# One own-key matmul per sequence for four heads, V stored whole, and reordered loads in a four-layer residual kernel

## The chip, the core and the metric

The kernel runs on one core of one Trainium2 chip. The metric is device time in microseconds (us) of one execution. Engines are called PE (TensorE), DVE (VectorE), ACT (ScalarE), POOL (GpSimd) and SP (the engine that issues most transfers).

## What is computed

The input `x` has 32 sequences of 32 tokens with 512 features. Four layers are added to it one after the other: attention with a paged cache, a gated feed-forward layer with adapters per sequence, a linear layer with adapters, and a linear layer with routed adapters. The diff touches the first layer and the loading of the second layer's adapters. Attention, cut to what matters:

```python
q, k, v = x @ Wq.T, x @ Wk.T, x @ Wv.T          # 32 query heads, 8 key heads of 128
q, k = rope(rmsnorm(q) * wq), rope(rmsnorm(k) * wk)
kc = k_cache[block_table]                       # 512 cached keys of each sequence, 16 pages
vc = v_cache[block_table]
keys = concat([kc, k]); vals = concat([vc, v])  # 512 + 32 own ones
scores = q @ keys.T * SCALE                     # four query heads share a key head
scores = where(valid, scores, -1e30)            # cached keys beyond the length are masked
x = x + (softmax(scores) @ vals) @ Wo.T
```

## The kernel before

**Projections.** 96 passes, each the product of one tile of 128 tokens (`TILES` is 8) with one block of 512 columns of Wq, Wk or Wv. `BLOCK_ORDER` is the order of the twelve blocks; blocks numbered 5 are V, and they come first and last, so passes 0 to 7 and 88 to 95 are V. An operand is split into a high part of type fp32r (a reduced form that PE multiplies faster) and a low part, and a pass is 12 matmuls (`project`, L652, L653 and L656). ACT makes high parts, DVE low parts (`split_xt`, `split_w`). Passes of Q and K are normed, turned by rope, transposed on PE (`turn`), copied into `stage` and stored to `q_d` and `k_d`. Passes of V are read by ACT (`v_hi`) and DVE (`v_lo`), in two buffers each, and both parts are stored to `v_d`. Between the passes DVE prepares the rope tables (`reduce_angle`, `rope_tables`). The PSUM bank of a pass is free for the fifth pass after it once its result is read.

**Attention.** Work goes by halves of the heads: 4 key heads and 16 query heads. A unit is one sequence in one half, 64 units in all (number `u`). A pair is one key head of a unit with its four query heads, so 4 pairs a unit and 256 in all (number `n`). For a pair PE does `scores(n + 2)` (L682, L683), the output product of an earlier tile (`output`, L724 to L726, one of 16 heads per pair, beginning with pair 16), `values(n)` and `turn_probs(n + 1)`. DVE masks the scores and takes the row minimum (L1178), ACT takes the exponentials (L962), DVE scales them by the reciprocal of their sum (L1184, L1186), PE transposes four blocks of 128 keys (L693), ACT copies them to `pT` (L969), and PE multiplies them with the cached values (L710, four fp32 matmuls, each two instructions in the trace).

**Own keys.** The 32 own keys of a pair are held three times side by side (L1187), so that high, low and high part of V meet high, high and low part of the probabilities: one transpose of 96 columns (L696), a cast on ACT (L970), a low part on DVE (`split_own`, L1194), and one fp32r matmul over 96 rows (L713) that closes the sum in `o_ps`. Each pair's output is then cast by ACT (`read_o`, L978) and split by DVE (`split_o`, L1202).

**Order.** Every engine's order is written out by hand, with semaphores between them. SP stores, then gathers the key pages into three buffers and fetches the adapters `b_gu` for the next layer (32 transfers, L550) behind the last gather. POOL loads queries, gathers cached values by row number (L1505) and loads the own values (`vown`, three transfers, L1510), two units ahead. PE starts when `ident` has landed:

```python
pe.wait_ge(ident_in, 16)
for i in range(PASSES):
    project(i)
```

## Time and profile before

| | us |
|---|---|
| median of three timed runs | 1556.18 |
| lowest, highest | 1553.42, 1559.29 |
| the profiled execution, its own time | 1548.4 |
| its span, first to last instruction | 1546.6 |

The profile shows one execution. It tells for each engine how long it was busy, what each instruction worked on, and what released an engine that had waited. Ends of matmuls are modelled, so a matmul's price is read from one start to the next, not from its duration. A row ending in brackets gives the idle time ahead of it and who ended that.

### The profile page before, as it was taken

How to read it: one execution, taken by the hardware profiler on the slowest of the kernel's cores; microseconds unless marked ns; L12 is line 12 of the kernel's file. 1: busy time of each engine (PE TensorE's matmuls, PEld its weight loads, DVE VectorE, ACT ScalarE, POOL GpSimd, SP SyncE). 2: the span in 40 equal slices, each digit the busy share in tenths (PEclk: the TensorE clock that was granted, in tenths of full speed). 3: DMA queues.
4: the chain of work that ended last, by engine and by line, in shares of the span. 5: the costliest groups of instructions: out<-in, count | busy, mean ns of one | idle time of the engine just before them, and what ended most of it. 6: DMA issues, size and time to landing. Idle time of an engine off the chain costs nothing.

```text
span 1546.6 us, 28402 instructions
## 1 busy us (share of the span) xinstructions
PE 1497.3 (97%) x8256; PEld 1240.9 (80%) x8256; DVE 938.3 (61%) x2538; ACT 692.5 (45%) x1942; POOL 597.2 (39%) x689
## 2 busy tenths in 40 slices
PE   6999999978999999999999999999888999999999
PEld 4788888867999999999999999999777888764564
DVE  5888888838877777777797777777633211111122
ACT  4577777636655555555565555555422111100010
POOL 0477777725544444444444444444401000000000
PEclk9999999999999999999999999999989999999999
DMA  6334344587767777777797777777885423300001
GB/s 252 130 110 137 110 137 131 165 320 233 207 209 211 211 212 210 210 212 214 237 285 212 208 208 211 210 211 212 198 192 169 119 82 109 109 11 0 0 1 54
DMA packets 273566, 257.48 MB, mean 166 GB/s; under 512 B 37666, under 2 KB 236962, under 8 KB 269986
## 3 DMA queue, kind: packets, MB, share of 16 engines
q1 hardware_dynamic: 239682, 150.79, 33.7%
q0 software_dynamic: 31744, 96.50, 20.9%
q10 hardware_dynamic: 2016, 8.64, 1.5%
q8 instruction: 64, 1.05, 0.3%
q14 instruction: 60, 0.49, 0.1%
HBM read 218.71 MB, written 31.46 MB: 162 GB/s over the span
## 4 chain that ended last, share of the span: by engine, by line
PE 89%; DVE 4%; DMA 3%; issue 1%; SPq 1%; ACT 1%; POOL 0%; ACTq 0%; DVEq 0%
PE o_ps L710 14%; PE sc L683 7%; PE pt_ps L693 7%; PE sc L682 7%; PE bank L832 5%; PE mm L656 5%; PE mm L652 5%; PE mm L653 5%; PE out_ps L725 4%; PE out_ps L726 4%; PE out_ps L724 4%; PE bank L788 3%; PE bank L784 3%; PE bank L792 3%; PE bank L798 2%; PE tn L666 2%
## 5 line engine op out<-in xcount | busy, mean ns | idle before, releaser
L1505 POOL DMA_INDIRECT vc<-in_vcache,vrow x256 | 251.6, 983 | 404.4 <-PE o_ps L713 345.3
L962 ACT ACTIVATE probs<-probs,rows 128x544 f32<-128x544 f32 x256 | 191.8, 749 | 370.9 <-DVE rows L1178 365.5
L710 PEld LDWEIGHTS o_ps<-pT,vc 128*128 128x128 f32 x2048 | 268.2, 192 | 46.9 <-ACT pT L969 15.1
L710 PE MATMUL o_ps<-pT,vc 128*128 128x128 f32 x2048 | 273.4, 277 | 16.9 <-DMA vown<-v_d 9.3
L1178 DVE CUSTOM_DVE_ANT_0 probs<-sc,mask 128x544 f32<-128x544 f32 x256 | 185.4, 724 | 9.6 <-PE sc L683 1.9
L652 PE MATMUL mm<-w_hi,xt_lo 128*128 128x512 f32 x384 | 160.9, 419 | 15.2 <-DMA ident<-in_const 12.2
L683 PE MATMUL sc<-kc,q 128*128 128x288 f32 x512 | 168.0, 410 | 0.0
L693 PE MATMUL pt_ps<-ident,probs 128*128 128x128 f32 x1024 | 161.3, 280 | 0.0
L1484 POOL TENSOR_TENSOR rstd<-var,halfs 128x4 f32<-128x4 f32 x80 | 117.9, 1473 | 112.4 <-DVE var L1138 112.4
L682 PE MATMUL sc<-kc,q 128*128 128x256 f32 x512 | 156.0, 387 | 4.1 <-DVE rows L1178 4.1
L656 PE MATMUL mm<-w_lo,xt_hi 128*128 128x512 f32 x384 | 153.3, 399 | 2.0 <-DVE w_lo L1119 2.0
L653 PE MATMUL mm<-w_hi,xt_hi 128*128 128x512 f32 x384 | 152.6, 397 | 0.0
L724 PE MATMUL out_ps<-wo_hi,oT_lo 128*128 128x512 f32 x256 | 152.4, 595 | 0.0
L969 ACT COPY pT<-pt_ps 128x512 f32<-128x512 f32 x256 | 150.2, 587 | 3.1 <-PE own_ps L696 3.1
L1184 DVE RECIPROCAL rows<-rows 128x1 f32<-128x1 f32 x256 | 41.8, 163 | 175.6 <-ACT probs L962 175.6
L1186 DVE TENSOR_SCALAR probs<-probs,rows 128x512 f32<-128x512 f32 x256 | 134.0, 523 | 9.0
L683 PEld LDWEIGHTS sc<-kc,q 128*128 128x128 f32 x512 | 98.4, 192 | 13.6
L693 PEld LDWEIGHTS pt_ps<-ident,probs 128*128 128x128 f32 x1024 | 108.7, 142 | 0.1
L1510 POOL DMA_DIRECT2D vown<-v_d x192 | 107.0, 571 | 0.1
L725 PE MATMUL out_ps<-wo_hi,oT_hi 128*128 128x512 f32 x256 | 101.4, 396 | 0.0
L726 PE MATMUL out_ps<-wo_lo,oT_hi 128*128 128x512 f32 x256 | 100.8, 394 | 0.0
L652 PEld LDWEIGHTS mm<-w_hi,xt_lo 128*128 128x128 f32 x384 | 73.9, 193 | 29.3 <-DMA ident<-in_const 12.2
(145 smaller groups left out, 2629.7 us busy)
## 6 DMA issues: line engine op xcount, KB each, us to landing
kc<-in_kcache SPq DMA_DIRECT2D x1024, 64.0 KB
q_d<-stage SPq DMA_DIRECT2D x64, 256.0 KB, 2.4
q<-q_d POOLq DMA_DIRECT2D x64, 256.0 KB
vown<-v_d POOLq DMA_DIRECT2D x192, 64.0 KB, 3.3
w_raw<-in_wqkv SPq DMA_DIRECT2D x11, 1024.0 KB, 5.8
wo_raw<-in_wo ACTq DMA_DIRECT2D x8, 1024.0 KB, 8.3
w_f<-in_w_gu SPq DMA_DIRECT2D x11, 512.0 KB, 3.8
b_gu<-in_b_gu SPq DMA_DIRECT2D x32, 172.0 KB, 16.5
```

Of the source, the lines that this page charges most:

```text
L652: nc.tensor.matmul(mm[:, b], xt_lo[:, tile, k], w_hi[:, blk % 2, k], start=(k == 0), stop=False)
L653: nc.tensor.matmul(mm[:, b], xt_hi[:, tile, k], w_hi[:, blk % 2, k], start=False, stop=False)
L656: last = nc.tensor.matmul(mm[:, b], xt_hi[:, tile, k], w_lo[:, blk % 2, k], start=False, stop=(k == KT - 1))
L682: nc.tensor.matmul(sc[:, SC0:512], q[:, u % 2, g, :], keys[:, 0:NPP // 2, cols], start=True, stop=True)
L683: nc.tensor.matmul(sc[:, 512:SC0 + KEYS], q[:, u % 2, g, :], keys[:, NPP // 2:NPP + 1, cols], start=True, stop=True).then_inc(scored, 1)
L693: nc.tensor.transpose(pt_ps[:, c * P:(c + 1) * P], probs[:, n % 2, c * P:(c + 1) * P], ident[:])
L710: nc.tensor.matmul(o_ps[:, n % 2, 0:P], vc[u % 2][:, c, D * g:D * g + D], pT[:, n % 2, c * P:(c + 1) * P], start=(c == 0), stop=False)
L724: nc.tensor.matmul(out_ps[:, b], oT_lo[:, b, h, :], wo_hi[:, h], start=(h == 0), stop=False)
L725: nc.tensor.matmul(out_ps[:, b], oT_hi[:, b, h, :], wo_hi[:, h], start=False, stop=False)
L962: nc.scalar.activation(probs[:, n % 2, 0:KEYS], probs[:, n % 2, 0:KEYS], ACT.Exp, bias=minv[:, n % 2:n % 2 + 1], scale=-1.0, accum_out=psu ...
L1178: nc.vector.tensor_tensor_reduce(out=probs[:, n % 2, 0:KEYS], in0=sc[:, SC0:SC0 + KEYS], in1=mask[:], scale=-SCALE, scalar=BIG, op0=ALU.ad ...
L1505: nc.gpsimd.indirect_dma_start(out=vc[u % 2][:, i, :], out_offset=None, in_=t["vcache"], in_offset=bass.IndirectOffsetOnAxis(ap=vrow[:, u, ...
```

## The change

- Own keys: DVE scales the own probabilities of the four pairs of a unit into four column blocks of `own_probs`. In the last pair of the unit PE transposes them once, DVE multiplies the result with the constant `diag` (a block-diagonal pattern of ones) into `own_diag` of four blocks (`place_own`), and PE multiplies that with the unit's own values `vown` in one fp32 matmul of 512 columns. It closes the sums of all four pairs, which now stand in one PSUM bank, two banks for the units in turn.
- V is kept unsplit: ACT copies a V pass into `stage`, which Q, K and V now share with four buffers. It is stored in four transfers, one per sequence; `vown` is loaded with one transfer, ahead of the gather. DVE no longer reads V passes.
- ACT casts and DVE splits the output once per unit (`read_o`, `split_o`), and the output product runs one pair later (`OUT_LAG`).
- Start: ACT issues the first four weight transfers; PE does three matmuls on zeros and doesn't wait for `ident` until the first `turn`; an exponential of one column is put behind the cosine on ACT.
- SP fetches the adapters `b_gu` between the gathers of 24 units of the second half, eight adapters in six units.

The diff, cut to its core (indentation shortened):

```diff
@@ -78,18 +79,17 @@
+    c[:, C_DIAG:C_DIAG + HKH * P] = row[:, None] // S == np.arange(HKH * P)[None, :] // P
...
-OWN_ROWS = 3 * S
...
-Q_STAGES = 3
-V_STAGES = 2
+STAGES = 4
...
@@ -109,14 +109,16 @@
-def stored(half, stage):
-    return 16 * len(range(stage, ROPED * (half + 1) // HALVES, Q_STAGES))
-def values_stored(half, stage):
-    return 32 * len(range(stage, VALUES * (half + 1) // HALVES, V_STAGES))
+READS = sorted(range(PASSES), key=lambda i: (i if is_v(i) else i + READ_LAG, is_v(i)))
+def stores_before(e):
+    return sum(SEQ_PER_TILE if is_v(i) else 1 for i in READS[e % STAGES:e:STAGES])
+def stored(half, j):
+    return 16 * sum(SEQ_PER_TILE if is_v(i) else 1 for i in range(PASSES * (half + 1) // HALVES)
+            if READS.index(i) % STAGES == j)
...
@@ -128,6 +130,9 @@
 def wo_split_slot(half, h):
...
+OUT_LAG = PAIRS + 1
...
@@ -167,10 +172,12 @@
-vown = sb(att, "vown", [P, 2, HKH, D], F32R)
-probs = sb(att, "probs", [P, 2, KEYS + OWN_ROWS])
+vown = sb(att, "vown", [P, 2, D])
+probs = sb(att, "probs", [P, 2, KEYS])
...
-pown = sb(att, "pown", [P, 2, P], F32R)
+own_probs = sb(att, "own_probs", [P, HKH * S])
+own_diag = sb(att, "own_diag", [P, HKH, P])
+diag = sb(att, "diag", [P, HKH, P])
...
@@ -436,20 +443,19 @@
     def store_turned(i):
...
-        r = roped_before(i)
+        e = READS.index(i)
...
-        sp.wait_ge(turn_read, r + 1)
-        sp.dma_start(to.rearrange("b d c -> d b c"), stage[:, r % Q_STAGES]).then_inc(q_stored[r % Q_STAGES], 16)
+        sp.wait_ge(turn_read, roped_before(i) + 1)
+        sp.dma_start(to.rearrange("b d c -> d b c"), stage[:, e % STAGES]).then_inc(stage_stored[e % STAGES], 16)
...
     def store_values(i):
...
-        j = values_before(i)
-        toks = slice(P * (i % TILES), P * (i % TILES + 1))
-        sp.wait_ge(v_hi_made, j + 1)
-        sp.dma_start(v_d[half, 0, toks, :], v_hi[:, j % V_STAGES].bitcast(F32)).then_inc(v_stored[j % V_STAGES], 16)
-        sp.wait_ge(v_lo_made, j + 1)
-        sp.dma_start(v_d[half, 1, toks, :], v_lo[:, j % V_STAGES].bitcast(F32)).then_inc(v_stored[j % V_STAGES], 16)
+        e = READS.index(i)
+        sp.wait_ge(v_read, values_before(i) + 1)
+        for b in range(SEQ_PER_TILE):
+            sp.dma_start(v_d[half, SEQ_PER_TILE * (i % TILES) + b].rearrange("g t d -> t g d"),
+                         stage[S * b:S * b + S, e % STAGES]).then_inc(stage_stored[e % STAGES], 16)
...
@@ -481,18 +487,17 @@
-    half, n = BLOCK_ORDER[0]
...
-    for k in range(KT):
-        sp.dma_start(w_raw[:, 0, k], t["wqkv"][half, n, :, k]).then_inc(w0_in[k], 16)
...
-    sp.dma_start(ident[:], t["const"][:, C_IDENT:C_IDENT + P]).then_inc(ident_in, 16)
...
+    sp.dma_start(ident[:], t["const"][:, C_IDENT:C_IDENT + P]).then_inc(ident_in, 16)
...
+    sp.dma_start(diag[:], t["const"][:, C_DIAG:C_DIAG + HKH * P].rearrange("p (g c) -> p g c", g=HKH)
+                 ).then_inc(diag_in, 16)
...
@@ -523,15 +528,19 @@
-    for j in range(Q_STAGES):
-        sp.wait_ge(q_stored[j], stored(1, j))
+    for j in range(STAGES):
+        sp.wait_ge(stage_stored[j], stored(1, j))
...
-    with sp.Fori(0, (B - lead) // K_BUFS) as i:
-        for j in range(K_BUFS):
-            gather(K_BUFS * i + lead + j, 1, j)
-    for b in range(B - (B - lead) % K_BUFS, B):
+    with sp.Fori(0, GROUPS) as g:
+        found = adapters(g * SEQ_PER_GROUP, SEQ_PER_GROUP, 15)
+        for j in range(2 * K_BUFS):
+            gather(2 * K_BUFS * g + lead + j, 1, j % K_BUFS)
+            for m in range(SEQ_PER_GROUP * j // (2 * K_BUFS), SEQ_PER_GROUP * (j + 1) // (2 * K_BUFS)):
+                sp.dma_start(b_gu[RANK * m:RANK * m + RANK, bass.ds(g, 1)].rearrange("p o w f -> p (o w f)"),
+                             t["b_gu"][bass.ds(found[m], 1)].rearrange("o p c -> (o p) c")).then_inc(bgu_in, 16)
+    for b in range(lead + 2 * K_BUFS * GROUPS, B):
...
@@ -684,41 +690,46 @@
     def turn_probs(n):
+        u, g = divmod(n, HKH)
...
-        if n == 0:
-            pe.wait_ge(v_lo_made, values_before(PASSES - MM_BANKS + 2) + 1)
-        else:
+        if n > 0:
...
-            nc.tensor.transpose(pt_ps[:, c * P:(c + 1) * P], probs[:, n % 2, c * P:(c + 1) * P], ident[:])
-        if n > 0:
-            pe.wait_ge(own_lo_made, n)
-        nc.tensor.transpose(own_ps[0:OWN_ROWS, 0:P],
-                            probs[:, n % 2, KEYS:KEYS + OWN_ROWS], ident[:]).then_inc(probs_turned, 1)
+            last = nc.tensor.transpose(pt_ps[:, c * P:(c + 1) * P], probs[:, n % 2, c * P:(c + 1) * P], ident[:])
+        last.then_inc(probs_turned, 1)
+        if g == HKH - 1:
+            pe.wait_ge(own_normed, n + 1)
+            if u == 0:
+                pe.wait_ge(v_read, VALUES)
+            else:
+                pe.wait_ge(own_made, u)
+            nc.tensor.transpose(own_ps[:, 0:P], own_probs[:], ident[:]).then_inc(own_turned, 1)
...
     def values(n):
...
-            pe.wait_ge(v_lo_made, VALUES)
-        elif n > 1:
-            pe.wait_ge(o_free, n - 1)
+            pe.wait_ge(v_read, VALUES)
+        elif g == 0 and u >= 2:
+            pe.wait_ge(o_free, u - 1)
...
-            pe.wait_ge(vown_in[u % 2], 16 * 3 * (u // 2 + 1))
...
-            nc.tensor.matmul(o_ps[:, n % 2, 0:P], vc[u % 2][:, c, D * g:D * g + D],
-                             pT[:, n % 2, c * P:(c + 1) * P], start=(c == 0), stop=False)
-        pe.wait_ge(own_lo_made, n + 1)
-        nc.tensor.matmul(o_ps[:, n % 2, 0:P], vown[0:OWN_ROWS, u % 2, g, :], pown[0:OWN_ROWS, n % 2, :],
-                         start=False, stop=True).then_inc(pv_done, 1)
+            last = nc.tensor.matmul(o_ps[:, u % 2, g * P:(g + 1) * P], vc[u % 2][:, c, D * g:D * g + D],
+                                    pT[:, n % 2, c * P:(c + 1) * P], start=(g == 0 and c == 0), stop=False)
+        last.then_inc(pv_done, 1)
+        if g == HKH - 1:
+            pe.wait_ge(own_made, u + 1)
+            pe.wait_ge(vown_in[u % 2], 16 * (u // 2 + 1))
+            nc.tensor.matmul(o_ps[:, u % 2], vown[:, u % 2], own_diag[:].rearrange("p g c -> p (g c)"),
+                             start=False, stop=True).then_inc(unit_done, 1)
...
     def output(s, h):
...
-        if h % REP == 0:
-            pe.wait_ge(o_free, PAIRS * (s + 1) - HKH + h // REP + 1)
+        if h == 0:
+            pe.wait_ge(o_free, SEQ_PER_TILE * (s + 1))
...
@@ -726,7 +737,9 @@
-    pe.wait_ge(ident_in, 16)
+    pe.wait_ge(warm, 1)
+    for _ in range(3):
+        nc.tensor.matmul(tn[:, 0], qn[:, 0, 0:P], qn[:, 0], start=True, stop=True)
...
@@ -737,13 +750,13 @@
-        if n >= PAIRS:
-            output(n // PAIRS - 1, n % PAIRS)
+        if n >= OUT_LAG:
+            output((n - OUT_LAG) // PAIRS, (n - OUT_LAG) % PAIRS)
...
-    for h in range(HQH):
-        output(STEPS - 1, h)
+    for j in range(ALL_PAIRS - OUT_LAG, ALL_PAIRS):
+        output(j // PAIRS, j % PAIRS)
...
@@ -950,11 +964,11 @@
     def read_values(i):
-        j = values_before(i)
+        e = READS.index(i)
...
-        if j >= V_STAGES:
-            act.wait_ge(v_stored[j % V_STAGES], 32 * (j // V_STAGES))
-        nc.scalar.copy(v_hi[:, j % V_STAGES], mm[:, i % MM_BANKS]).then_inc(v_hi_made, 1)
+        if e >= STAGES:
+            act.wait_ge(stage_stored[e % STAGES], 16 * stores_before(e))
+        nc.scalar.copy(stage[:, e % STAGES].rearrange("p b c -> p (b c)"), mm[:, i % MM_BANKS]).then_inc(v_read, 1)
...
@@ -967,24 +981,20 @@
-        nc.scalar.copy(pown[0:OWN_ROWS, n % 2], own_ps[0:OWN_ROWS, 0:P]).then_inc(own_hi_made, 1)
-    def read_o(n):
-        s, k = divmod(n, PAIRS)
-        b, g = divmod(k, HKH)
-        act.wait_ge(pv_done, n + 1)
-        if k == 0 and s >= 2:
+    def read_o(u):
+        s, b = divmod(u, SEQ_PER_TILE)
+        act.wait_ge(unit_done, u + 1)
+        if b == 0 and s >= 2:
...
-        nc.scalar.copy(oT_hi[:, s % 2, REP * g:REP * g + REP, S * b:S * b + S],
-                       o_ps[:, n % 2, 0:P].rearrange("p (h t) -> p h t", h=REP)).then_inc(o_hi_made, 1)
+        nc.scalar.copy(oT_hi[:, s % 2, :, S * b:S * b + S],
+                       o_ps[:, u % 2].rearrange("p (h t) -> p h t", h=HQH)).then_inc(o_hi_made, 1)
...
     def load_wo(half, j):
...
-            for r in range(Q_STAGES):
-                act.wait_ge(q_stored[r], stored(1, r))
-            for r in range(V_STAGES):
-                act.wait_ge(v_stored[r], values_stored(1, r))
+            for e in range(STAGES):
+                act.wait_ge(stage_stored[e], stored(1, e))
...
@@ -993,6 +1003,9 @@
+    half, n = BLOCK_ORDER[0]
+    for k in range(KT):
+        act.dma_start(w_raw[:, 0, k], t["wqkv"][half, n, :, k]).then_inc(w0_in[k], 16)
...
@@ -1022,14 +1035,15 @@
+            nc.scalar.activation(minv[:, 0:1], trig[:, 0:1], ACT.Exp)
...
-        if n > 0:
-            read_o(n - 1)
...
+        if n % HKH == 0 and n > 0:
+            read_o(n // HKH - 1)
...
@@ -1183,23 +1189,28 @@
-        nc.vector.tensor_scalar(probs[:, n % 2, 0:L], probs[:, n % 2, 0:L], rinv[:, n % 2:n % 2 + 1], None, ALU.mult)
-        nc.vector.tensor_scalar(probs[:, n % 2, KEYS:KEYS + OWN_ROWS].rearrange("p (j t) -> p j t", j=3),
-                                probs[:, n % 2, L:KEYS].unsqueeze(1).to_broadcast([P, 3, S]),
-                                rinv[:, n % 2:n % 2 + 1], None, ALU.mult).then_inc(normed, 1)
-    def split_own(n):
-        dve.wait_ge(own_hi_made, n + 1)
-        lows = slice(2 * S, 3 * S)
-        nc.vector.tensor_tensor(pown[lows, n % 2], own_ps[lows, 0:P], pown[lows, n % 2].bitcast(F32),
-                                ALU.subtract).then_inc(own_lo_made, 1)
-    def split_o(n):
-        s, k = divmod(n, PAIRS)
-        b, g = divmod(k, HKH)
-        dve.wait_ge(o_hi_made, n + 1)
-        heads = (slice(None), s % 2, slice(REP * g, REP * g + REP), slice(S * b, S * b + S))
-        nc.vector.tensor_tensor(oT_lo[heads], o_ps[:, n % 2, 0:P].rearrange("p (h t) -> p h t", h=REP),
+        nc.vector.tensor_scalar(probs[:, n % 2, 0:L], probs[:, n % 2, 0:L], rinv[:, n % 2:n % 2 + 1], None,
+                                ALU.mult).then_inc(normed, 1)
+        u, g = divmod(n, HKH)
+        if g == 0 and u >= 1:
+            dve.wait_ge(own_turned, u)
+        nc.vector.tensor_scalar(own_probs[:, S * g:S * g + S], probs[:, n % 2, L:KEYS],
+                                rinv[:, n % 2:n % 2 + 1], None, ALU.mult).then_inc(own_normed, 1)
+    def place_own(u):
+        dve.wait_ge(own_turned, u + 1)
+        if u == 0:
+            dve.wait_ge(diag_in, 16)
+        else:
+            dve.wait_ge(unit_done, u)
+        nc.vector.tensor_tensor(own_diag[:], own_ps[:, 0:P].unsqueeze(1).to_broadcast([P, HKH, P]), diag[:],
+                                ALU.mult).then_inc(own_made, 1)
+    def split_o(u):
+        s, b = divmod(u, SEQ_PER_TILE)
+        dve.wait_ge(o_hi_made, u + 1)
+        heads = (slice(None), s % 2, slice(None), slice(S * b, S * b + S))
+        nc.vector.tensor_tensor(oT_lo[heads], o_ps[:, u % 2].rearrange("p (h t) -> p h t", h=HQH),
...
@@ -1285,6 +1295,7 @@
+            dve.wait_ge(block_done, 1)
...
@@ -1303,9 +1314,8 @@
-        if n > 0:
-            split_o(n - 1)
-        split_own(n)
+        if n % HKH == HKH - 1:
+            place_own(n // HKH)
...
@@ -1315,9 +1325,11 @@
-        if n % PAIRS == 0 and n >= 2 * PAIRS:
+        if n % HKH == 0 and n > 0:
+            split_o(n // HKH - 1)
+        if n % PAIRS == 1 and n >= 2 * PAIRS:
...
-    split_o(ALL_PAIRS - 1)
+    split_o(UNITS - 1)
...
@@ -1500,21 +1512,17 @@
-            pool.wait_ge(pv_done, HKH * (u - 1))
+            pool.wait_ge(unit_done, u - 1)
+        pool.dma_start(vown[:, u % 2], v_d[half, b].rearrange("g t d -> (g t) d")).then_inc(vown_in[u % 2], 16)
...
-        for j, part in enumerate((0, 1, 0)):
-            pool.dma_start(vown[S * j:S * j + S, u % 2].rearrange("p g d -> p (g d)").bitcast(F32),
-                           v_d[half, part, S * b:S * b + S, :]).then_inc(vown_in[u % 2], 16)
...
     def wait_for_stores(half):
-        for j in range(Q_STAGES):
-            pool.wait_ge(q_stored[j], stored(half, j))
-        for j in range(V_STAGES):
-            pool.wait_ge(v_stored[j], values_stored(half, j))
+        for j in range(STAGES):
+            pool.wait_ge(stage_stored[j], stored(half, j))
```

## Rows read from the trace of the kernel before

**Rows 1.** The page: busy us of each engine, share of the span, instructions.
```profile
PE 1497.3 (97%) x8256; PEld 1240.9 (80%) x8256; DVE 938.3 (61%) x2538; ACT 692.5 (45%) x1942; POOL 597.2 (39%) x689
```

**Rows 2.** Waits of PE: total us, times, longest us.
```profile
PE mm L652 <- DMA ident<-in_const: 12.2, 1, 12.2
PE o_ps L710 <- DMA vown<-v_d: 9.3, 2, 4.7
```

**Rows 3.** Windows: busy us of the engines, PE clock, DMA share, GB/s.
```profile
12.20:46.00 33.80, 28.78 (x107) 22.48 (x107) 25.06 (x47) 11.79 (x20) 0.00 (x0) 0.95 0.58 226
780.00:795.00 15.00, 15.00 (x104) 13.70 (x103) 13.86 (x40) 9.85 (x28) 8.62 (x13) 1.00 1.00 306
```

**Rows 4.** Timeline of the start: start us, us, engine, line, operation, [idle before].
```profile
3.59 1.28 ACT L913 ACT_TABLE_LOAD   x1 [3.59 <-issue]
...
9.36 0.62 ACT L921 CAST w_hi<-w_raw 128x512 fp32r<-128x512 f32 x1 [0.54 <-DMA w_raw<-in_wqkv]
...
12.19 0.80 PE L652 MATMUL mm<-w_hi,xt_lo 128*128 128x512 f32 x1 [12.19 <-DMA ident<-in_const]
...
17.11 0.39 PE L652 MATMUL mm<-w_hi,xt_lo 128*128 128x512 f32 x1
...
27.76 0.39 PE L656 MATMUL mm<-w_lo,xt_hi 128*128 128x512 f32 x1
...
37.47 0.68 DVE L1127 TENSOR_TENSOR v_lo<-mm,v_hi 128x512 fp32r<-128x512 f32 x1
38.07 0.68 DVE L1119 TENSOR_TENSOR w_lo<-w_raw,w_hi 128x512 fp32r<-128x512 f32 x1
...
46.01 0.50 PE L656 MATMUL mm<-w_lo,xt_hi 128*128 128x512 f32 x1 [1.99 <-DVE w_lo L1119]
```

**Rows 5.** Timeline between the projections and attention, ACT and PE.
```profile
321.49 0.59 ACT L957 CAST v_hi<-mm 128x512 fp32r<-128x512 f32 x1 [6.57 <-DMA v_d<-v_lo]
...
323.49 0.91 PE L682 MATMUL sc<-kc,q 128*128 128x256 f32 x2 [4.11 <-DVE rows L1178]
...
338.47 0.75 ACT L962 ACTIVATE probs<-probs,rows 128x544 f32<-128x544 f32 x1 [5.34 <-issue]
```

**Rows 6.** Timeline of one pair before the output matmuls begin, DVE.
```profile
355.85 0.30 DVE L1187 TENSOR_SCALAR probs<-probs,rows 128x96 f32<-128x96 f32 x1
...
356.07 0.28 DVE L1202 TENSOR_TENSOR oT_lo<-o_ps,oT_hi 128x128 fp32r<-128x128 f32 x1
...
356.71 0.72 DVE L1178 CUSTOM_DVE_ANT_0 probs<-sc,mask 128x544 f32<-128x544 f32 x1
...
358.35 0.16 DVE L1184 RECIPROCAL rows<-rows 128x1 f32<-128x1 f32 x1 [0.91 <-ACT probs L962]
...
358.95 0.31 DVE L1187 TENSOR_SCALAR probs<-probs,rows 128x96 f32<-128x96 f32 x1
```

**Rows 7.** Timeline of one pair with its output matmuls, PE.
```profile
599.63 0.60 PE L682 MATMUL sc<-kc,q 128*128 128x256 f32 x2
...
602.06 0.31 PE L713 MATMUL o_ps<-pown,vown 96*128 96x128 f32 x1
602.20 0.62 PE L693 MATMUL pt_ps<-ident,probs 128*128 128x128 f32 x4
...
602.77 0.60 PE L682 MATMUL sc<-kc,q 128*128 128x256 f32 x2
```

**Rows 8.** Timeline of the down projection, fp32 matmuls, PE.
```profile
1368.50 9.61 PE L832 MATMUL bank<-act_t,w_d 128*128 128x512 f32 x22
1377.95 1.03 PE L836 MATMUL bank<-low,a_gu 128*128 128x256 f32 x4
```

**Rows 9.** Timeline of the last units, the SP queue and PE.
```profile
1105.07 20.80 SPq L550 DMA_DIRECT2D b_gu<-in_b_gu  x32
...
1121.20 2.04 PE L710 MATMUL o_ps<-pT,vc 128*128 128x128 f32 x8 [4.69 <-DMA vown<-v_d]
...
1126.72 1.05 PE L710 MATMUL o_ps<-pT,vc 128*128 128x128 f32 x8
```

58 lines of the change are left out of this document (25 added, 33 removed).

## Prediction

> **What bounds the kernel now.** I read the page first: its engine line says that TensorE (PE) is busy 1497 of 1546.6 us [rows 1]. So time can only come from PE's work or from its 49 us of idle time, and everything another engine saves counts only where PE waits for it. The list of PE's waits comes next: one wait of 12.2 us for the identity matrix at the start, two of 4.7 us for `vown` [rows 2]. The windows show where the DMA engines are full [rows 3]. Then I read the timeline in the five places that the diff touches: the first eight passes [rows 4], the change from projections to attention [rows 5], a pair before the output matmuls begin [rows 6], a pair with them [rows 7], and the last units [rows 9]. The reader should see three regimes. From pair 16 on PE runs without a gap, 3.14 us a pair (602.77 - 599.63). In the first 16 pairs a loop through VectorE (DVE) and ScalarE (ACT) sets 3.10 us a pair. And a handful of stalls each cost twice, once as idle time and once as matmuls at the lower clock behind them.
>
> **The own keys on PE.** Per pair the change removes the 96-row transpose (L696) and the own-key matmul (L713). Five transposes start at 602.20 and the next pair at 602.77: 0.114 us each [rows 7]. For L713 there are two readings. By starts, 602.06 to 602.20, it is 0.14. By closing the cycle it is less. In a stretch of fp32 alone, 22 instructions of 512 columns take 9.45 us [rows 8], 0.430 each; I let shorter ones cost in proportion to their columns. A pair holds 2x256 and 2x288 columns of scores (0.913), eight of 128 for the values (0.859), three fp32r matmuls of 512 at 0.227 (47 steps in 10.65 us, [rows 4]; 0.680) and 0.570 of transposes. That is 3.022, which leaves 0.12. Removed per unit of four pairs: 4 x (0.12 to 0.14 + 0.114) = 0.94 to 1.02. Added per unit: one transpose (0.114) and one fp32 matmul of 512 columns, which is two instructions, 0.859: 0.97. The net is -0.05 to +0.03 us a unit. Over 64 units with a margin for order effects that is -5 to +5 us; I take 0. Four heads at once save nothing on PE, because three quarters of `own_diag` are zeros that are streamed all the same.
>
> The 128-column fp32r matmul costs 0.12 to 0.14 us here, where a quarter of a 512-column one would be 0.057 [rows 4, 7]. The Trainium skill ("FP8 and Floating Point Precision", TensorE Precision Notes) says that true fp32 takes four passes through the array, against the one pass of its reduced form. The row of fp32 agrees (0.859 is 3.8 times 0.227); taken strictly, the removed matmul would be one pass of 128 columns, and the sum would come out 18 us higher, which is rival (b).
>
> **The first 16 pairs.** The DVE and ACT loop of one pair is [rows 6]: own-key scaling at 355.85, `split_o` at 356.07, `split_own` until 356.71, masking and exps until 358.35, reciprocal and scaling until 358.95. That closes 3.10 us. The change takes out `split_o` and `split_own` per pair (0.64) and shrinks 0.22 to about 0.15 (32 columns for 96): 2.39. Per unit `place_own` comes in ahead of the masking, a 512-column operation, and those step at 0.60 (37.47 to 38.07, [rows 4]). The loop is then 4 x 2.39 + 0.60 = 10.2 us a unit; PE's own work without outputs is 4 x (3.14 - 0.68) = 9.8. So 2.54 a pair; `split_o` of a whole unit sits behind the masking, beside the exps (0.75, [rows 5]), and costs nothing while it stays under that. Fifteen steps of 0.55 give 8; two of DVE's slots are crowded by `split_wo`, and transfers are now asked for faster, so I take 7. Bounds: 1 if the loads set the pace, 9. One more pair without output (`OUT_LAG`) only moves 0.68 us of PE to the end.
>
> **From pair 17 on.** The loop (2.54) is far under PE's 3.14, so DVE's savings are worth nothing. The new wait is PE's for `own_made`. The own probabilities are turned at the end of the iteration before; PE then has scores, output and values ahead of it, 0.91 + 0.68 + 0.86 = 2.45 us. DVE needs at most the rest of `norm_probs` (0.5) and 0.7 for `place_own`. I count 1.2 us of slack and nothing lost. Queued behind it on DVE is the masking, which has as much slack.
>
> **The start.** PE waits until 12.19 for `ident`, although the casts it needs come earlier; the last of the four weight casts starts at 9.36 [rows 4]. The change drops that wait, and it puts four weight transfers on ACT's queue, whose six issues now keep the first table load until 3.59: 0.48 each, so ACT starts 1.9 us later, its first cast at 6.8 and the fifth done by 9.9, DVE with the fourth weight at about 10.6. The three warm-up matmuls (six instructions, about 0.86 each at the lower clock) fit before 8. Pass 0 took 4.92 us, most of it at the lower of the two clocks (1.2 GHz), and 17.11 becomes 11 (at 2.4 GHz) to 13.3. What is late next is DVE: it stands between PE and the low half of the next weights, for which PE waited until 46.01, the last matmul of pass 8. DVE was busy for 25.1 of the 33.8 us up to there [rows 3]; without `v_lo` (8 x 0.6) that is 20.3, so it can't be done before 32.5. PE from 13.3 on needs seven passes of 2.72 and eleven matmuls, until 34.9. Neither runs without waiting for the other; I take 37. With a little for slow matmuls behind the stall: 9.5 us, bounds 5 and 12.
>
> **Projections to attention.** ACT's read of a V pass waited 6.57 us for a store of `v_lo`, DVE's masking stood behind it and PE waited 4.11 [rows 5]. DVE no longer reads V, so this wait goes: 4.1 plus slow matmuls behind it. But SP now issues four stores a pass instead of two, beside two gathers, and ACT's `load_wo` still waits for the last store before it can reach the exps of 338.47. The wait moves there. I take 1.5 us, bounds -1 and 4.
>
> **The adapter fetches.** 32 of them, 172 KB each, are issued in a row from 1105.07 on, 20.8 us, and the last two units' V arrives late: PE idles 4.69 us before 1121.20, and the iteration to 1126.72 takes 5.5 for 3.14 at the lower clock [rows 9]. That is 7.1 us, and it happens twice (together 9.3 idle, [rows 2]), 14.5 in all with the second, whose matmuls stay slow a little longer. The change spreads the fetches over 24 units: 1.3 a unit, some 0.9 us of SP's 12.5. Gain 14.5; bounds 5 and 15.5, since a late transfer can turn up elsewhere. In the drain, output (15, 0) now waits for the whole last unit's `split_o`, with one output as cover: 0.8 lost.
>
> **Sum.** 9.5 + 1.5 + 7 + 0 + 14.5 - 0.8 = 31.7. The profiled execution took 1548.4 us (span 1546.6), 7.8 below the median of the three timed runs, 1556.2, so I take the difference from the median: 1524.5, rounded to 1525 us. The bounds of the terms, not all at one end, give 1512 to 1540 for this case.
>
> **Rivals.** (a) The V transfers are late elsewhere. At 780 the second half of Wo is loaded and the DMA engines are already 100% busy [rows 3]; the fetches of the first group fall just there. For it: no room. Against it: `vown` is now a third of its bytes, and PE had no wait there. Two stalls like the old ones return 14.5: 1540. (b) The own-key step is dearer, L713 costing only what a quarter of a 512-column one does, 0.057: 64 x 4 x 0.07 = 18 us, so 1543. Against it: the closed cycle. (c) The start gives little, because the clock falls in the gap behind the warm-up and DVE's reductions set the pace as before: 1531. (d) Slower: `place_own` lands late in every unit. DVE takes it behind `norm_probs`, which waits for the exps; PE's own matmul, then the next transposes, wait for it. Beyond my slack of 1.2 us each further 0.1 costs 6.4 us; from 0.5 on (32 us) the gain is gone, and at 1 us late it is 1525 + 64 = 1589. For it: DVE order is strict, and there is one `own_ps`. Against it: DVE idles 0.91 us before the reciprocal even in the tightest pairs [rows 6].
>
> **How the numbers follow.** Forecast 0.68, (a) 0.12, (b) 0.07, (c) 0.08, (d) 0.05. The time is that of the forecast; the range that leaves out 2 in 10 is 1510 to 1543. A measurement of this kernel can tell about 0.5% (8 us) from no change. All cases but (d) are faster by more; mixtures of (a), (b) and (c) put some weight on no change: faster 0.87, same 0.07, slower 0.06.
>
> **What would show it.** PE's first matmul of pass 0 near 8 us, and no wait for `ident`; the last matmul of pass 8 near 37 instead of 46. Pairs 2 to 15 at about 2.55. From pair 17 on four pairs in 12.5 to 12.6 us, with the two own matmuls at 0.86 together. No idle time of PE for `own_diag`. No wait of 4.7 us near the last units, and none in the stretch in which Wo is loaded. The prediction is wrong if a unit with outputs takes over 12.8 us, or if the wait for V returns anywhere.

## The result, and the profile after

The changed kernel took 1531.6 us, median of 4 runs (1529.15 to 1533.99), against 1555.38 for the kernel before (4 runs, 1553.42 to 1559.29). The ratio is 0.984, 95% interval 0.982 to 0.987: faster by 1.6%, 24 us, where 31 us were forecast. A repetition with both kernels on one chip, told below, gave 1531.97 against 1551.19, ratio 0.989 (0.987 to 0.991): 19 us. The changed kernel's time is the same in both; single executions of the kernel before lie between 1547 and 1559, so the gain is known as 19 to 24 us.

The traces give less: the profiled executions took 1548.40 and 1533.99, 14.4 apart. That of before was one of its shortest and that of after its longest. The table sets the two traces side by side; scores(n) is the first matmul of pair n's scores, and the last column is what the stretch down to that mark gained or lost.

| start of | before | after | after - before | this stretch |
|---|---|---|---|---|
| scores(0), in the last V passes | 315.54 | 307.46 | -8.1 | -8.1 |
| scores(4), unit 1 | 342.26 | 332.50 | -9.8 | -1.7 |
| scores(20), unit 5 | 392.24 | 376.85 | -15.4 | -5.6 |
| scores(248), unit 62 | 1108.45 | 1103.03 | -5.4 | +10.0 |
| transposes of y | 1164.54 | 1147.08 | -17.5 | -12.0 |
| last instruction of PE | 1542.39 | 1527.99 | -14.4 | +3.1 |

Four stretches gain about what was forecast or somewhat less, and the one from scores(20) to scores(248) loses 10 us where nothing was forecast. The small loss of the last line is taken up at the end. The page of the changed kernel, answering to [rows 1]:

```profile
PE 1503.0 (98%) x7942; PEld 1213.9 (79%) x7942; DVE 855.9 (56%) x2139; ACT 667.6 (44%) x1495; POOL 527.9 (34%) x561
```

PE is busy for 6 us more than before, and the span is 14 us shorter: all of the gain was idle time. DVE lost 82 us of work. PE's waits, answering to [rows 2]:

```profile
PE o_ps L718 <- ACT pT L983: 8.7, 3, 8.4
PE mm L656 <- DVE xt_lo L1126: 5.5, 3, 2.2
PE bank L811 <- DVE low L1349: 2.6, 1, 2.6
PE bank L797 <- ACT w_f_hi L1086: 1.8, 1, 1.8
```

`ident` and `vown` are gone. In their place the longest wait is one for `pT`, 8.4 us. It is this one, in the timeline between projections and attention, answering to [rows 5]:

```profile
318.23 0.59 ACT L983 COPY pT<-pt_ps 128x512 f32<-128x512 f32 x1
326.32 2.05 ACTq L1000 DMA_DIRECT2D wo_raw<-in_wo  x4
328.42 0.75 ACT L976 ACTIVATE probs<-probs,rows 128x544 f32<-128x544 f32 x1 [9.59 <-issue]
...
329.78 2.08 PE L718 MATMUL o_ps<-pT,vc 128*128 128x128 f32 x8 [8.39 <-ACT pT L983]
```

ACT's queue holds the four loads of Wo until the last V store has landed (326.32), and the exps of pair 2 stand behind them. "issue" names no releaser; the line above it does. The start, answering to [rows 4]:

```profile
6.28 1.28 ACT L926 ACT_TABLE_LOAD   x1 [6.28 <-issue]
7.57 0.62 ACT L926 CAST xt_hi<-xt 128x512 fp32r<-128x512 f32 x1
...
8.97 0.50 PE L656 MATMUL mm<-w_hi,xt_lo 128*128 128x512 f32 x1 [2.05 <-DVE xt_lo L1126]
...
24.46 0.50 PE L656 MATMUL mm<-w_hi,xt_lo 128*128 128x512 f32 x1 [1.23 <-DVE xt_lo L1126]
...
29.69 0.50 PE L656 MATMUL mm<-w_hi,xt_lo 128*128 128x512 f32 x1 [2.19 <-DVE xt_lo L1126]
...
39.81 0.60 ACT L951 ACTIVATE sq<-mm 128x512 f32<-128x512 f32 x1 [2.13 <-PE mm L660]
```

Pass 0 begins 3.2 us earlier, and in this trace at the higher clock (1.00 over the window from 8 to 12 us; 0.72 there in the second trace of the same kernel). Pass 8 is read at 39.81, where its last matmul alone began at 46.01 before. A unit with its output matmuls, answering to [rows 7], from the last pair of one unit into the next:

```profile
585.35 1.05 PE L718 MATMUL o_ps<-pT,vc 128*128 128x128 f32 x8
586.24 1.02 PE L724 MATMUL o_ps<-own_diag,vown 128*128 128x512 f32 x2
587.10 0.60 PE L698 MATMUL pt_ps<-ident,probs 128*128 128x128 f32 x4
587.54 0.60 PE L688 MATMUL sc<-kc,q 128*128 128x256 f32 x2
...
590.05 0.60 PE L698 MATMUL pt_ps<-ident,probs 128*128 128x128 f32 x4
590.49 0.60 PE L688 MATMUL sc<-kc,q 128*128 128x256 f32 x2
...
596.37 0.27 PE L706 MATMUL own_ps<-ident,own_probs 128*128 128x128 f32 x1
596.48 0.60 PE L688 MATMUL sc<-kc,q 128*128 128x256 f32 x2
```

The own matmul takes 0.86 (586.24 to 587.10) and its transpose 0.11, 0.97 together, as costed. From scores(20) to scores(100) a unit takes 12.74 us, before 12.57. So what was removed was worth 12.57 + 0.97 - 12.74 = 0.80 a unit, 0.20 a pair. The trace says the same: a pair without own parts takes 2.94 to 2.95 (590.49 - 587.54), before 3.14.

### The profile page after: what moved, and what is told of

Same layout as the page of the kernel before. It is cut to its first block, busy times and chain, and to the rows that moved or that the text cites. A ratio compares the mean times of both kernels' runs of the same rounds, so it can differ in the third digit from the quotient of the medians.

```text
span 1532.2 us, 26705 instructions
## 1 busy us (share of the span) xinstructions
PE 1503.0 (98%) x7942; PEld 1213.9 (79%) x7942; DVE 855.9 (56%) x2139; ACT 667.6 (44%) x1495; POOL 527.9 (34%) x561
## 4 chain that ended last, share of the span: by engine, by line
PE 91%; DVE 3%; SPq 2%; DMA 2%; issue 1%; ACT 1%; ACTq 0%; DVEq 0%
PE o_ps L718 15%; PE sc L689 8%; PE pt_ps L698 7%; PE sc L688 7%; PE bank L845 5%; PE mm L656 5%; PE mm L660 5%; PE mm L657 5%; PE out_ps L737 4%; PE out_ps L736 4%; PE out_ps L735 4%; PE o_ps L724 4%; PE bank L797 2%; PE bank L801 2%; PE bank L805 2%; PE bank L811 2%
## 5 line engine op out<-in xcount | busy, mean ns | idle before, releaser
L718 PEld LDWEIGHTS o_ps<-pT,vc 128*128 128x128 f32 x2048 | 267.8, 192 | 36.1 <-ACT pT L983 14.5
L1516 POOL DMA_DIRECT2D vown<-v_d x64 | 36.9, 577 | 402.7 <-PE o_ps L724 402.7
L698 PE MATMUL pt_ps<-ident,probs 128*128 128x128 f32 x1024 | 154.1, 273 | 0.0
L698 PEld LDWEIGHTS pt_ps<-ident,probs 128*128 128x128 f32 x1024 | 122.6, 141 | 33.3 <-issue 33.2
L1192 DVE TENSOR_SCALAR probs<-probs,rows 128x512 f32<-128x512 f32 x256 | 130.5, 510 | 9.0
L962 ACT ACTIVATE tq<-mm,rstd 128x128 f32<-128x128 f32 x320 | 91.1, 375 | 0.4 <-POOL rstd L1496 0.3
```

The costliest lines, as they stand in the source:

```text
L698: last = nc.tensor.transpose(pt_ps[:, c * P:(c + 1) * P], probs[:, n % 2, c * P:(c + 1) * P], ident[:])
L718: last = nc.tensor.matmul(o_ps[:, u % 2, g * P:(g + 1) * P], vc[u % 2][:, c, D * g:D * g + D], pT[:, n % 2, c * P:(c + 1) * P], start=(g = ...
```

## The experiments

Each kernel was profiled and, unless said, timed beside the kernel before. The mark tables and the unit times (scores(20) to scores(100), divided by 20) are read from the traces as above.

**1. The kernel before again, once.** No edit.

> The kernel before, unchanged, profiled a second time. The two traces shown account for a gain of 14.4 us, the medians for 24. If executions of the kernel before differ in one place (I suspect the two waits for V at its last units, or the first passes), this trace is 3 to 8 us longer than the first and shows where. If they differ by the clock, every stage is longer by the same share, up to 0.5%.

It took 1547.11 us with the same stages as the first trace within 4 us everywhere (transposes of y at 1164.49). Neither trace caught one of the long executions, so the place of the spread was not seen. The times tell something all the same: 13 timed executions of the kernel before run from 1547.2 us at a mean granted clock of 0.993 to 1558.7 us at 0.987. A mean clock lower by 0.006 goes with 11 us. So the executions probably differ by how long PE stays at the lower clock; in which stalls is open.

**2. The adapter fetches back in one block.**

```
-            with sp.Fori(0, GROUPS) as g:
-                found = adapters(g * SEQ_PER_GROUP, SEQ_PER_GROUP, 15)
...
+            for b in range(lead + 2 * K_BUFS * GROUPS, B):
+                gather(b, 1, (B + b) % K_BUFS)
+            with sp.Fori(0, GROUPS) as g:
+                for j, r in enumerate(adapters(g * SEQ_PER_GROUP, SEQ_PER_GROUP, 15)):
+                    sp.dma_start(b_gu[...], t["b_gu"][bass.ds(r, 1)]...)
```

> The changed kernel with the 32 adapter fetches back in one block behind the last gather. Theory (the fetches in a row hold up the last two units' V): two waits of PE for V or own values of over 4 us each return, and the time rises by 13 to 16 us, to about 1546. Rival (the unsplit V, with a third of the bytes for the own values, had already cured it, and the moved fetches bought nothing): no wait over 1 us near the last units, and under 3 us in time.

1552.67 us (10 runs, 1548.58 to 1557.09), ratio to before 1.001 (0.9995 to 1.003): the whole gain of the change is gone. Its trace, PE's timeline near the last units:

```profile
1119.16 2.05 PE L718 MATMUL o_ps<-pT,vc 128*128 128x128 f32 x8 [5.25 <-DMA vc<-in_vcache,vrow]
1140.11 2.04 PE L718 MATMUL o_ps<-pT,vc 128*128 128x128 f32 x8 [6.16 <-DMA vc<-in_vcache,vrow]
```

Both waits are back, now for the V cache, 11.4 us in place of 9.3. From scores(0) to the transposes of y this trace takes 855.3 us, the changed kernel's 839.6: 15.7. The theory holds in the trace, and the rival falls. The medians say 21 us, more than its 13 to 16, and the runs spread over 8.5 us again with clocks of 0.987 to 0.990, where the changed kernel's runs show 0.992 to 0.995 and spread over 5. So these two stalls probably cost more than one trace shows, and the lower mean clock of the longer runs says where the rest may go. It fits this that the medians are further apart than the two traces, though there is no trace of a long execution to show it.

**3. The old start in the changed kernel.**

```
-            pe.wait_ge(warm, 1)
-            for _ in range(3):
-                nc.tensor.matmul(tn[:, 0], qn[:, 0, 0:P], qn[:, 0], start=True, stop=True)
+            pe.wait_ge(ident_in, 16)
...
+            for k in range(KT):
+                sp.dma_start(w_raw[:, 0, k], t["wqkv"][half, n, :, k]).then_inc(w0_in[k], 16)
```

> The changed kernel with the start of the kernel before: the first weights issued by SyncE, the identity matrix early and waited for, no matmuls to warm up. Theory (the start is worth what its trace shows): pass 0 begins at 12.2 instead of 9.0, its matmuls run at the lower clock, scores(0) begins 8 us later than 307.5, and the time rises by 8. Rival (VectorE sets the pace from pass 8 on, so that the lead is lost there): scores(0) at most 3 us later, the time at most 3 us longer. Second rival (the warm-up matmuls bring the clock, the order of loads nothing) can't be told apart from the theory here.

1534.96 us (4 runs), 3 us above the changed kernel's 1532. The trace, PE in the first passes:

```profile
12.34 0.79 PE L659 MATMUL mm<-w_hi,xt_lo 128*128 128x512 f32 x1 [12.34 <-DMA ident<-in_const]
...
31.85 0.50 PE L659 MATMUL mm<-w_hi,xt_lo 128*128 128x512 f32 x1 [1.38 <-DVE xt_lo L1122]
...
40.97 0.50 PE L663 MATMUL mm<-w_lo,xt_hi 128*128 128x512 f32 x1 [0.89 <-DVE w_lo L1129]
```

The wait for `ident` is back whole, 12.3 us, and scores(0) comes at 308.49, 1.0 later than 307.46. The rest of the time is one V wait of 1.7 us at 796 and what follows it. The theory is wrong and the first rival right: 12 us of idle time taken away at the start bought about 1 us at scores(0), because the changed kernel waits 5.5 us for `xt_lo` where this one waits 1.4, and its clock falls to 0.84 from 32 to 40 us where this one's stays at 1.00.

**4. The other side: fetches and new start alone in the kernel before.** The edits of 2 and 3 the other way round; own keys and V as before.

> The kernel before with two parts of the change alone: the fetches between the gathers, and the new start (weights from ScalarE's queue, identity matrix late, warm-up matmuls). Own keys and V as before. Theory (fetches 15 to 17 us; the start 1 us by itself, as its removal from the changed kernel showed): scores(0) within 2 us of 315, the time 16 to 18 us below before, leaving 4 to 8 us for own keys and V. Rival (the start needs no help from V): scores(0) at 308, the time 22 to 25 us below before, so that own keys and V are worth nothing.

1539.91 us (4 runs) against 1551.17, ratio 0.992 (0.989 to 0.995): 11 us, less than either theory. scores(0) comes at 315.60, against 315.54. Here the start buys nothing that can be seen. PE in the first passes, then ACT's wait up to 60 us, then two places in the attention:

```profile
9.01 0.79 PE L649 MATMUL mm<-w_hi,xt_lo 128*128 128x512 f32 x1 [2.77 <-DVE xt_lo L1116]
...
29.43 0.80 PE L649 MATMUL mm<-w_hi,xt_lo 128*128 128x512 f32 x1 [5.01 <-DVE xt_lo L1116]
...
46.63 0.79 PE L653 MATMUL mm<-w_lo,xt_hi 128*128 128x512 f32 x1 [3.15 <-DVE w_lo L1123]
...
766.32 1.13 PE L709 MATMUL o_ps<-pT,vc 128*128 128x128 f32 x8 [1.54 <-DMA vown<-v_d]
...
806.70 1.27 PE L709 MATMUL o_ps<-pT,vc 128*128 128x128 f32 x8 [2.47 <-DMA vown<-v_d]
```
```profile
ACT v_hi L958 <- DMA v_d<-v_lo: 10.5, 3, 6.0
```

The same line of the kernel before, up to 60 us:

```profile
ACT v_hi L957 <- DMA v_d<-v_lo: 4.9, 2, 2.9
```

PE starts 3.2 us earlier and has lost it by 47: ACT waits 10.5 us for stores of `v_lo`, where it was 4.9. And the spread fetches meet the transfers of Wo and of the three-part `vown`: scores(200) is at 963.81, 6.1 us later than before. This is my rival (a), at work in the kernel whose V is still split. At the end the spread fetches give what was forecast: from scores(248) to the transposes of y it takes 41.4 us, before 56.1, so 14.7 are gained and 6.1 given back. In the changed kernel's traces the same V wait is smaller: none in the first, 1.1 us in the second, and 1.7 and 2.2 in experiments 3 and 5. Its V differs in the bytes, in one transfer for three and in its place ahead of the gather; which of these counts was not tried.

**5. Which part of the V handling shortened the first passes? One more DVE operation a pass.**

```
+                if 1 <= i <= TILES:
+                    dve.wait_ge(block_done, i)
...
+                    nc.vector.tensor_tensor(qn[:, 1], mm[:, (i - 1) % MM_BANKS],
+                                            xt_hi[:, i - 1]..., ALU.subtract).then_inc(extra, 1)
```

> The changed kernel with one more VectorE operation of 512 columns in each of the first eight passes, of the size and place of the old v_lo, and PE's bank wait on it. Its result is used by nothing. Theory (VectorE's free time in the V passes is what made the first 300 us shorter): scores(0) 4 to 7 us later than 307.5, the time 4 to 7 us longer. Rival (the stores and their buffers did it): scores(0) less than 1.5 us later, no difference in time.

scores(0) at 307.86, 0.4 later; 1534.77 us (4 runs), 3 above the changed kernel, of which this trace has 4 us behind a V wait of 2.2 us between pairs 150 and 200. The theory falls: the relief of DVE alone is not what the first passes gained from.

**6. The wait for stores, with the halved bytes.**

```
+                if 2 <= i < TILES:
+                    act.wait_ge(stage_stored[(e - 2) % STAGES], 16 * (stores_before(e - 2) + SEQ_PER_TILE))
```

> The changed kernel in which ScalarE's read of a V pass waits, in the first eight passes, until the V stores of two passes earlier have landed, as with the two V buffers of the kernel before (the bytes per pass stay halved). Theory (those waits for stores on ScalarE, not VectorE's work and not the identity matrix, cost the first passes their 7 us): PE waits for xt_lo or w_lo up by 3 to 8 us, scores(0) at 310.5 to 315. Rival (halving the stored bytes is what counts): stores land in time, scores(0) within 1.5 us of the changed kernel run beside it.

1533.11 us (4 runs) against 1531.97 for the changed kernel beside it; scores(0) at 308.14 against 306.92, 1.2 later. ACT's wait is there, but hardly reaches PE:

```profile
ACT stage L973 <- DMA v_d<-stage: 5.6, 1, 5.6
```

So each of the three suspects alone, start, DVE work, number of buffers, gives back 0.4 to 1.2 us of 8.1. Even these lie within the spread: kernels whose first passes are those of the changed one have scores(0) at 307.46, 306.92, 306.51 (experiment 9) and 309.29 (experiment 2). Only the two groups are clearly apart: 306.5 to 310.6 in every trace with the new V handling, with the old start or the new, and 313.8 to 315.6 in every trace with the old one. Within the V handling, the bytes stored are what is left besides several parts acting together: in the kernel before, ACT's next V read waits for a store which waits for DVE's `v_lo`, which waits for ACT's `v_hi`, and `xt_lo` and `w_lo` stand on DVE behind it. Which of the two it is was not tried, so that cause stays open.

**7. The price of the own-key matmul, from above.** Kernel before, L713 issued twice; the own keys count double.

```
+                nc.tensor.matmul(o_ps[:, n % 2, 0:P], vown[0:OWN_ROWS, u % 2, g, :], pown[0:OWN_ROWS, n % 2, :],
+                                 start=False, stop=False)
```

> The kernel before with the own-key matmul (96 rows, 128 columns, fp32r) issued twice in each pair, so that the own keys count twice. It measures the price of that matmul. Theory (one pass of 128 columns, a quarter of the 0.227 us of one with 512): 0.06 us a pair, a unit of four pairs from 12.56 to 12.80 us, 15 us in all. Rival (the prediction's 0.12 to 0.14 us): a unit from 12.56 to 13.06 or 13.12, 31 to 36 us in all.

**8. And from below.** Kernel before without L713; the own values are left out.

> The kernel before without its own-key matmul (the own keys' values are left out of the output). With it issued twice a pair grew by 0.11 us. Theory (a matmul of 128 columns hides part of the drain of the fp32 matmuls ahead of it, so that removing the only one saves less than adding another costs): a unit of four pairs from 12.56 to 12.32 us, 0.06 a pair, 14 to 17 us in all. Rival (its price is the same both ways): 12.56 to 12.10 us, 0.11 to 0.12 a pair, 28 to 31 us in all.

Doubled: 1578.4 us (4 runs), ratio 1.020 (1.016 to 1.024), a unit of 12.99. Left out: 1540.61, ratio 0.994 (0.992 to 0.996), a unit of 12.42. Against 12.57, adding a second matmul costs 0.105 us a pair, and taking the only one out gives 0.038. Neither theory has its figure: 12.99 lies between the 12.80 and 13.06 expected of experiment 7, nearer the prediction's price, and 12.42 lies above both the 12.32 and the 12.10 expected of experiment 8. PE's timeline of the doubled kernel, then of the one without:

```profile
599.50 1.05 PE L710 MATMUL o_ps<-pT,vc 128*128 128x128 f32 x8
600.30 0.31 PE L713 MATMUL o_ps<-pown,vown 96*128 96x128 f32 x1
600.45 0.28 PE L715 MATMUL o_ps<-pown,vown 96*128 96x128 f32 x1
600.56 0.62 PE L693 MATMUL pt_ps<-ident,probs 128*128 128x128 f32 x4
```
```profile
593.11 1.05 PE L710 MATMUL o_ps<-pT,vc 128*128 128x128 f32 x8
594.00 0.60 PE L693 MATMUL pt_ps<-ident,probs 128*128 128x128 f32 x4
```

Each L713 has a step of 0.11 to 0.15. But the eight instructions in front of it, which take 0.80 to 0.81 to the next start with L713 behind them (599.50 to 600.30), take 0.89 with the fp32 transposes behind them (593.11 to 594.00). Averaged from 400 to 700 us, 0.08 of its step in the kernel before, 0.14 [rows 7], is bought back there, and the four transposes of `probs` behind it take 0.463 with it and 0.437 without. That leaves 0.09 as its price on PE.

The 0.038 is less, because in experiment 8 PE no longer sets the pace. PE's next scores wait for DVE's masking of the last ones. The end of a masking and the scores behind it, in experiment 8 and then in the kernel before:

```profile
594.36 0.08 DVE L1176 DVE_READ_ACCUMULATOR2_ANT rows<- 128x1 f32 x1
594.55 0.64 PE L682 MATMUL sc<-kc,q 128*128 128x256 f32 x2
```
```profile
602.17 0.08 DVE L1178 DVE_READ_ACCUMULATOR2_ANT rows<- 128x1 f32 x1
602.77 0.60 PE L682 MATMUL sc<-kc,q 128*128 128x256 f32 x2
```

Without L713 the scores start 0.11 behind the masking, and so they do in pair after pair; that is the distance of the first 16 pairs of the kernel before too, where the loop through DVE and ACT sets 3.10 us a pair. With L713 it is 0.52 here, 0.55 on average. And 12.42 a unit is 3.10 a pair: the same loop. So experiment 8 measured how far that loop lies below PE's 3.14, and not the price of the matmul. The changed kernel, whose loop is shorter, gives that price: 0.20 a pair for L713 and its transpose, of which the transpose is 0.11 (the step of `own_ps` in either kernel), so 0.09 for L713. Adding 0.105 and removing 0.09 are close.

It follows that DVE's savings were needed here. PE's pairs without the own matmul take 2.94 and 3.05 us in the changed kernel, and a loop of 3.10 would have held them up. An estimate from these steps: 0.16 + 0.16 + 0.05, some 0.4 us a unit, over 20 us in all.

**9. The own matmul in reduced precision.** The changed kernel; the low parts of own probabilities and own values are left out.

```
-        vown = sb(att, "vown", [P, 2, D])
+        vown = sb(att, "vown", [P, 2, D], F32R)
-        own_diag = sb(att, "own_diag", [P, HKH, P])
+        own_diag = sb(att, "own_diag", [P, HKH, P], F32R)
```

> The changed kernel with own_diag and vown as fp32r, so that the own-key matmul of 512 columns is one reduced pass. The low parts of own keys' probabilities and values are left out. Theory (fp32 costs 3.8 times the reduced form, the rest of a unit stays): the two instructions of 0.86 us become one of 0.23, a unit goes from 12.74 to 12.11 us, 40 us in all. Rival (place_own or ScalarE becomes the bound of a unit): a unit of 12.3 or more and idle time of PE for own_diag or pT, 28 us or less.

1502.82 us (4 runs), ratio 0.968 (0.966 to 0.971), 29 us under the changed kernel. A unit takes 12.11, exactly the 0.63 less: the own matmul is PE time and nothing else. The same shift at the neighbours shows: value matmuls 0.81 in front of it and 0.32 for itself, 1.13 together, where the exact form takes 0.89 and 0.86 (585.35 to 587.10). PE's timeline and then two of its waits; the one for `vc` was nothing and 1.1 in the two traces of the changed kernel:

```profile
584.25 1.05 PE L718 MATMUL o_ps<-pT,vc 128*128 128x128 f32 x8
585.06 0.48 PE L724 MATMUL o_ps<-own_diag,vown 128*128 128x512 f32 x1
585.38 0.60 PE L698 MATMUL pt_ps<-ident,probs 128*128 128x128 f32 x4
```
```profile
PE o_ps L718 <- ACT pT L983: 8.5, 3, 8.2
...
PE o_ps L718 <- DMA vc<-in_vcache,vrow: 4.5, 3, 1.9
```

Of the expected 40, 11 are missing, and most of them lie where the rival did not look: three waits for V while Wo and the fetches are loaded (735 to 775), one ahead of scores at 940, and slow matmuls behind each. The Trainium skill ("FP8 and Floating Point Precision", TensorE Precision Notes) says that true fp32 needs four passes through the array. The trace agrees: 0.86 against 0.23 (0.86 less 0.63), 3.7 times.

**10. Wo's wait moved behind the exps, four loads in a row.**

```
-                    for e in range(STAGES):
-                        act.wait_ge(stage_stored[e], stored(1, e))
+                    act.wait_ge(block_done, PASSES)
...
+                if half == 0 and h == 0:
+                    for e in range(STAGES):
+                        act.wait_ge(stage_stored[e], stored(1, e))
```

> The changed kernel with ScalarE's wait for the last V stores moved from ahead of the first Wo load to ahead of the first split of Wo, eight pairs later. Theory (the wait for V's store, gone from the read of a V pass, now stands ahead of exps(2) and costs PE its 8.4 us of idle time at 330): PE's wait for pT in that place falls under 1.5 us, scores(4) begins 6 to 8 us earlier, the time falls by 6 to 8. Rival (the own values or the gathers of the first unit land no earlier, and the wait moves once more): scores(4) at most 2 us earlier, and a wait of PE for vown, vc or kc of 4 us or more.

1529.12 us (4 runs, 1522.36 to 1531.44; its trace is of the longest). From scores(0) to scores(4) it takes 15.8 us, the changed kernel 25.0. But at scores(8) a new wait of 2.7 stands; to scores(20) the lead is 6.3.

**11 and 12. The changed kernel unchanged, and beside it experiment 10 with one load a pair.**

```
-    return TILES * PAIRS * half + (WO_GROUP * j + 5 if half else 0)
+    return TILES * PAIRS * half + (WO_GROUP * j + 5 if half else j)
```

> The changed kernel, unchanged, timed beside the version with Wo's wait moved and profiled a second time. Expected: a ratio to before of 0.984 to 0.988 as in the first measurement, the same 8.4 us wait of PE at 330 us, scores(4) 25 us behind scores(0), a unit of 12.74 us. The first passes may differ by up to 3 us.

> The changed kernel with Wo's wait for the V stores moved to its first split, and its four loads issued one per pair in place of four in a row ahead of exps(2). Theory (what is left of the wait after the first attempt is ScalarE issuing the four loads): scores(4) at most 15 us behind scores(0), no wait of PE over 1 us between the passes and pair 8, the time 7 to 10 us below the changed kernel run beside it. Rival (gathers or own values are late next): a PE wait over 2 us for kc, vc or vown in the first 16 pairs, at most 4 us of gain.

The unchanged kernel: 1531.97 us (4 runs), the wait for `pT` 8.0 us, scores(4) 24.7 us behind scores(0), a unit of 12.74. The moved loads: 1528.43 us (4 runs, 1526.90 to 1529.89), ratio to before 0.985 (0.984 to 0.987), against 0.989 (0.987 to 0.991). This is the lowest median of a version that computes everything, 3.5 us below the changed kernel and 0.7 below experiment 10; the two intervals overlap by a hair, so it beats the kernel before surely and the changed one probably. scores(4) comes 15.2 us behind scores(0), but of the 9.5 us so won 6 are gone by scores(16). The timeline of ACT and PE with the moved loads, and two windows with PE's clock, the DMA share and GB/s last:

```profile
319.24 0.75 ACT L976 ACTIVATE probs<-probs,rows 128x544 f32<-128x544 f32 x1 [1.05 <-DVE rows L1186]
...
321.62 0.75 ACT L976 ACTIVATE probs<-probs,rows 128x544 f32<-128x544 f32 x1 [1.07 <-DVE rows L1186]
...
324.00 0.75 ACT L976 ACTIVATE probs<-probs,rows 128x544 f32<-128x544 f32 x1 [1.07 <-DVE rows L1186]
...
336.89 1.19 PE L688 MATMUL sc<-kc,q 128*128 128x256 f32 x2 [4.29 <-issue]
```
```profile
320.00:330.00 10.00, 10.00 (x67) 8.22 (x66) 7.35 (x23) 5.44 (x13) 2.20 (x4) 1.00 1.03 411
330.00:340.00 10.00, 5.71 (x28) 4.63 (x27) 3.75 (x12) 2.42 (x7) 3.41 (x4) 0.79 1.07 344
```

The rival holds in the main. PE now waits at the first scores of unit 2; the profile names no releaser, but that instruction needs the gathered keys and q, and the DMA engines are full, with Wo, the V stores and the gathers at once. The wait has probably moved from a queue to bandwidth.

## Why the prediction was right, and where it was not

The time of 1531.6 lies in the range and in the forecast case's own bounds (1512 to 1540), 7 us above the figure; of 31.7 us gained in the sum, 19 to 24 were there. Step by step:

**The adapter fetches: right.** 14.5 forecast; 12.0 between the traces, with the drain's 0.8 against it and the output matmuls of one pair, about 0.7, moved there by `OUT_LAG`, so 13.5; experiment 4 gives 14.7 in the last stretch, experiment 2 15.7 in the trace and 21 in the medians. Both V waits near the end are gone. Rival (a) did not decide, but it is real: 1.5 and 2.5 us of it in experiment 4, 1.7 and 2.2 us in experiments 3 and 5, and 1.1 us at 793 in the second trace of the changed kernel, where my prediction had said that no such wait returns. I had V's smaller loads as an argument against it; the traces fit that, but no run has them alone.

**The start: right in size, wrong in cause.** 9.5 forecast, 8.1 found. First matmul at 9 (forecast 8), last matmul of pass 8 at 39.4 (forecast 37). I had put most of it on `ident`, the warm-up and the clock. Undoing these costs 1.0 us at scores(0); doing them alone in the kernel before buys nothing. The gain comes with the new handling of the V passes, 7 us even with the old start (308.49 against 315.54). Which part of that handling it is stays open; what the traces show is that ACT no longer waits for a store of `v_lo`. I had read that wait at 321.49 [rows 5] and not looked for it in the first eight V passes, where the trace of before has it twice, 4.9 us. DVE's work, which I had named as late next, is worth 0.4 us by itself. My rival (c) was right about the start itself and wrong about the sum.

**Projections to attention: right.** 1.5 forecast, 1.7 found. The wait did move to `load_wo` as said, and grew from 5.3 to 9.6 us on ACT; removing it whole is worth 3.5 us, probably as bandwidth takes over.

**The first 16 pairs: a term too large.** 7 forecast; 4.3 from scores(4) to scores(16). To scores(20) it is 5.6, of which about 0.7 is the output of one pair, only moved to the end. The loop without own keys is right: exps at 319.24, 321.62 and 324.00 with the moved loads step at 2.38, forecast 2.39. Over the 12 pairs from scores(4) on it was 2.74 a pair, forecast 2.54. Per unit I allowed 0.60 for `place_own`; units took 11.38, 10.69 and 10.84 us, 0.5 to 1.2 above my 10.2. The fourth pair of a unit also carries the own matmul on PE and the scaling and transpose in one chain, which I had laid side by side; that this is what costs the difference was not tried.

**The own keys on PE: the step that failed.** Forecast: removed 0.94 to 1.02 a unit, added 0.97, net nothing. Added is right, 0.97. Removed was 0.80, so a unit grew by 0.17 us and 57 of them by 10.0. At 12.74 it stayed under the 12.8 from which I had called the prediction wrong, and above my 12.5 to 12.6. The term mis-sized is L713: 0.12 to 0.14 forecast, 0.09 by its removal in the changed kernel. The reading by starts, 0.14, missed that the value matmuls ahead of it take 0.08 more when it is gone. The reading by a closed cycle costed the other members at steps from other surroundings: it had 3.02 for a pair without L713, where the changed kernel's pair (2.94) with a transpose (0.11) makes 3.05. Rival (b) named the term and its direction, at 0.07 chance, but its 0.057 was too low; its 18 us put the whole difference on all 64 units, and the trace shows 10 in 57.

I also wrote that from pair 17 on DVE's savings are worth nothing, since their loop is far under PE's 3.14. In the kernel before that loop was 3.10, only 0.04 under it. Without a shorter loop some 0.4 of the 0.80 removed from PE could not have been collected, by the estimate above; experiment 8, with the old loop, collected 0.04 a pair of 0.09. Rival (d), a late `place_own`, did not come: PE's waits hold none for `own_diag`.

**The clock and the spread: not in the sum.** I read the gains in an execution 7.8 us shorter than the median and took them off the median, as if long executions lost no more to the same stalls. The changed kernel has fewer stalls and runs at a higher mean clock.

**The feed-forward part: not in the sum.** +3.1 us between the two traces, with one wait of 1.8 for `w_f_hi` and a stretch at the lower clock. But this part is the same code in all kernels, and in their traces it took 376.6 to 381.2 us; the second trace of the changed kernel has 377.9, the first of the kernel before 377.9. So the spread between executions covers it, and no part of it can be put down to the change.
